# Attention reordered on all engines, with two query buffers and additions in pieces of 512

## The edit

The query buffer qT is doubled and loaded one tile ahead. On TensorE the logits of banks 0 and 1 of the next tile move from the end of a tile to behind score unit 5, and the check stands behind unit 1. On ScalarE the weighting of head 1 is split from its relu, and the second one stands behind the first high part. On GpSimd each addition of 1024 becomes two of 512. On VectorE the second half of the scores comes behind the first eight group maxima. The loops of SyncE and TensorE now hold two tiles.

```diff
--- before.py
+++ after.py
@@ -1205,7 +1205,7 @@
         v = buf("v", [P, 2, TB, D], FP32R)
         ik = buf("ik", [P, SEQ], FP32R)
         iq = buf("iq", [P, 2, IH, P], FP32R)
-        qT = buf("qT", [P, 2, DC, P], FP32R)
+        qT = buf("qT", [P, 2, 2, DC, P], FP32R)
         iwp = buf("iwp", [P, IH])
         iwd = buf("iwd", [P, IH])
         x1t = buf("x1t", [P, D])
@@ -1330,11 +1330,12 @@
                     sp.wait_ge(s_set, at(i * 2))
                 sp.dma_start(iwd[:], d.iw[:, bass.ds(i, 1), :].rearrange("p t h -> p (t h)")).then_inc(iwd_loaded, 16)
 
-            def load_q(i):
+            def load_q(i, parity):
                 i = at(i)
-                if positive(i):
-                    sp.wait_ge(l_done, at(i * NKN))
-                sp.dma_start(f32(qT[:]), d.qT[bass.ds(i, 1), :, :, :, :].rearrange("t p a c q -> (t p) a c q")
+                if not isinstance(i, int) or i > 1:
+                    sp.wait_ge(l_done, at((i - 1) * NKN))
+                sp.dma_start(f32(qT[:, parity, :, :, :]),
+                             d.qT[bass.ds(i, 1), :, :, :, :].rearrange("t p a c q -> (t p) a c q")
                              ).then_inc(q_loaded, 16)
 
             def load_x1(i):
@@ -1348,7 +1349,7 @@
                 sp.wait_ge(x2_set, at(i + 1))
                 sp.dma_start(d.x2[bass.ds(row, P), :], x2t[:]).then_inc(x2_stored, 16)
 
-            def tile(i, b, j, started=2, more=2):
+            def tile(i, b, j, parity, started=2, more=2):
 
                 if j == 0 and started > 0:
                     load_k(b, (0, 1))
@@ -1362,32 +1363,34 @@
                     if j == TB - 2:
                         load_ik(b + 1)
                     load_iq(i + 2)
-                if started > 0:
-                    if j == 0:
-                        load_k(b, (2, 3))
-                    load_q(i)
+                if j == 0 and started > 0:
+                    load_k(b, (2, 3))
+                if started > 0 and more > 0:
+                    load_q(i + 1, 1 - parity)
                 if more > 1:
                     load_iwp(i + 2)
                 if j == 0 and started > 0:
                     load_v(b)
 
             def batch(b, first=False, last=False):
-                tile(b * TB, b, 0, started=0 if first else 2)
-                tile(b * TB + 1, b, 1, started=1 if first else 2)
-                with sp.Fori(2, TB - 2) as j:
-                    tile(b * TB + j, b, None)
-                tile(b * TB + TB - 2, b, TB - 2, more=1 if last else 2)
-                tile(b * TB + TB - 1, b, None, more=0 if last else 2)
+                tile(b * TB, b, 0, 0, started=0 if first else 2)
+                tile(b * TB + 1, b, 1, 1, started=1 if first else 2)
+                with sp.Fori(1, TB // 2 - 1) as pair:
+                    tile(b * TB + 2 * pair, b, None, 0)
+                    tile(b * TB + 2 * pair + 1, b, None, 1)
+                tile(b * TB + TB - 2, b, TB - 2, 0, more=1 if last else 2)
+                tile(b * TB + TB - 1, b, None, 1, more=0 if last else 2)
 
             load_ik(0)
             load_iq(0)
             load_iwp(0)
             load_iwd(0)
-            load_q(0)
+            load_q(0, 0)
             load_k(0, range(NKN))
             load_v(0)
             load_iq(1)
             load_iwp(1)
+            load_q(1, 1)
             batch(0, first=True)
             with sp.Fori(1, BATCH - 1) as b:
                 batch(b)
@@ -1443,7 +1446,8 @@
                                 kc == 0, kc == TB - 1)
                 ins.then_inc(o_done, 1)
 
-            def logits(i, banks):
+            def logits(i, parity, banks):
+                qh, ql = qT[:, parity, 0, :, :], qT[:, parity, 1, :, :]
                 pe.wait_ge(q_loaded, (i + 1) * 16)
                 for n in banks:
                     pe.wait_ge(k_loaded[n], (i // TB + 1) * 64)
@@ -1451,7 +1455,7 @@
                         pe.wait_ge(m_set, i * NKN + n - 1)
                     keys = slice(n * KN, (n + 1) * KN)
                     for c in range(DC):
-                        ins = three(lp[:, n % 2, :], (qT[:, 0, c, :], qT[:, 1, c, :]),
+                        ins = three(lp[:, n % 2, :], (qh[:, c, :], ql[:, c, :]),
                                     (kT[:, 0, c, keys], kT[:, 1, c, keys]), c == 0, c == DC - 1)
                     ins.then_inc(l_done, 1)
 
@@ -1462,20 +1466,22 @@
                     pe.wait_ge(x2_set, i)
                 pe.matmul(op[0:1, KN - 1:KN], off[:], off[:], start=True, stop=True).then_inc(check_done, 1)
 
-            def tile(i, first=False, more=2):
+            def tile(i, parity, first=False, more=2):
 
                 def units(ns):
                     for n in ns:
                         if more > 1:
                             score_unit(i + 1, n)
 
-                units((0,))
+                units((0, 1))
                 if not first:
                     check(i - 1)
-                units((1, 2, 3))
+                units((2, 3, 4))
                 if not first:
-                    logits(i - 1, (2, 3))
-                units((4, 5))
+                    logits(i - 1, 1 - parity, (2, 3))
+                units((5,))
+                if more > 0:
+                    logits(i, parity, (0, 1))
                 if not first:
                     transposes(i - 1, 0)
                 units((6,))
@@ -1488,18 +1494,18 @@
                         transposes(i - 1, c)
                         values(i - 1, c - 1)
                     values(i - 1, NKN - 1)
-                if more > 0:
-                    logits(i, (0, 1))
 
             pe.wait_ge(const_set, 6)
             for n in range(NU):
                 score_unit(0, n)
-            tile(0, first=True)
-            tile(1)
-            with pe.Fori(2, NT - 1) as i:
-                tile(i)
-            tile(NT - 1, more=1)
-            tile(NT, more=0)
+            tile(0, 0, first=True)
+            tile(1, 1)
+            with pe.Fori(1, NT // 2 - 1) as pair:
+                tile(2 * pair, 0)
+                tile(2 * pair + 1, 1)
+            tile(NT - 2, 0)
+            tile(NT - 1, 1, more=1)
+            tile(NT, 0, more=0)
 
         @block.scalar
         def _(act):
@@ -1513,11 +1519,14 @@
                     else:
                         act.wait_ge(s_set, (i - 1) * 2 + half + 1)
                 act.activation(relus[:, head, keys], zp[:, n % 2, :], ACT.Relu).then_inc(relu_set, 1)
-                if head == 1:
+
+            def weight(i, half):
+                keys = slice(half * HALF, (half + 1) * HALF)
+                if half == 0:
                     act.wait_ge(iwp_loaded, (i + 1) * 16)
-                    act.wait_ge(relu_set, i * NU + n + 1)
-                    act.activation(relus[:, 1, keys], relus[:, 1, keys], ACT.Copy,
-                                   scale=iwp[:, 1:2]).then_inc(weighted, 1)
+                act.wait_ge(relu_set, i * NU + UNITS.index((1, half)) + 1)
+                act.activation(relus[:, 1, keys], relus[:, 1, keys], ACT.Copy,
+                               scale=iwp[:, 1:2]).then_inc(weighted, 1)
 
             def high(i, c):
                 act.wait_ge(pt_done, i * NKN + c + 1)
@@ -1545,27 +1554,38 @@
                 act.wait_ge(check_done, i + 1)
                 act.activation(redo[:], op[0:1, KN - 1:KN], ACT.Sign).then_inc(redo_set, 1)
 
+            def relus_of(i, ns):
+                for n in ns:
+                    relu(i, n)
+                    if n == UNITS.index((1, 0)):
+                        weight(i, 0)
+
             def tile(i, parity, first=False, more=2):
                 if not first:
                     left_out(i - 1, sc[:, 1 - parity, :])
                 if more > 1:
-                    relu(i + 1, 0)
+                    relus_of(i + 1, (0,))
                 if not first:
                     check_result(i - 1)
                 if more > 1:
-                    for n in range(1, 5):
-                        relu(i + 1, n)
+                    relus_of(i + 1, range(1, 6))
                 if not first:
                     exponentials(i - 1)
-                for c in range(NKN):
-                    if not first:
-                        high(i - 1, c)
-                    if c > 0 and more > 1:
-                        relu(i + 1, 4 + c)
+                    high(i - 1, 0)
+                if more > 1:
+                    weight(i + 1, 1)
+                    relus_of(i + 1, (6,))
+                if not first:
+                    high(i - 1, 1)
+                if more > 1:
+                    relus_of(i + 1, (7,))
+                if not first:
+                    high(i - 1, 2)
+                    high(i - 1, 3)
 
             act.wait_ge(const_set, 6)
-            for n in range(NU):
-                relu(0, n)
+            relus_of(0, range(NU))
+            weight(0, 1)
             tile(0, 0, first=True)
             tile(1, 1)
             with act.Fori(1, NT // 2 - 1) as pair:
@@ -1598,14 +1618,19 @@
```

(30 more changed lines are left out.)

## The computation

```python
x = x + 0.5 * ffn(layernorm(x))
x = x + attention(layernorm(x))
x = x + 0.5 * ffn(layernorm(x))

def attention(x):                       # x: 4 x 2048 x 256
    Q, K, V = split(x @ w_qkv.T + b_qkv);  Q, K = rope(Q), rope(K)
    iq = (x @ w_iq.T + b_iq).reshape(B, S, 4, 64)
    ik = x @ w_ik.T + b_ik
    iw = x @ w_iw.T + b_iw
    scores = einsum('bhqk,bqh->bqk', relu(einsum('bqhd,bkd->bhqk', iq, ik)), iw)
    mask = top 64 keys of each query by scores
    attn = softmax(Q @ K.T / 16 where mask else -inf)
    return (attn @ V) @ w_o.T + b_o
```

## Baseline

| what | value |
|---|---|
| median of three runs | 3047.7 us (3044.53 to 3049.52) |
| the profiled execution | 3046.54 us, span 3044.7 us |
| TensorE (PE) busy | 2607.9 us (86%) |
| VectorE (DVE) busy | 2318.7 us (76%) |
| ScalarE (ACT) busy | 1589.6 us (52%) |
| GpSimd (POOL) busy | 1465.0 us (48%) |
| a relu on ScalarE, 128x1024 | 1022 ns, 512 of them |
| an addition on GpSimd, 128x1024 | 2381 to 2399 ns, 384 of them |
| mean granted TensorE clock | 0.937 |

### Profiler output for the unedited kernel

How to read it: one execution, slowest core, us unless ns; L and a number is a source line. 1 busy time by engine, 2 the same in 40 slices (tenths; PEclk the granted TensorE clock), 3 DMA queues, 4 the chain that set the end, 5 groups by cost and what they waited for, 6 DMA issues and landing times. The chain is left out here.

```text
span 3044.7 us, 50766 instructions
## 1 busy us (share of the span) xinstructions
PE 2607.9 (86%) x14188; PEld 2101.3 (69%) x14188; DVE 2318.7 (76%) x7838; ACT 1589.6 (52%) x2065; POOL 1465.0 (48%) x972
## 2 busy tenths in 40 slices
PE   4999899899478889788988488888788888799999
PEld 3777777777356777667776367767677766688888
DVE  4677777777278888878888878888788888466666
ACT  2444444544256666556665256666566665244443
POOL 0232232322477777667776367777677775000000
PEclk7999999999789999999999789999899999899999
DMA  3354554544811111321112131111421111121221
GB/s 90 102 152 130 150 150 123 159 135 129 249 28 42 42 42 42 98 96 42 42 42 55 41 121 37 35 42 42 129 75 36 37 42 38 34 63 62 62 62 55
DMA packets 231285, 239.54 MB, mean 79 GB/s; under 512 B 43856, under 2 KB 176976, under 8 KB 230736
## 3 DMA queue, kind: packets, MB, share of 16 engines
q1 hardware_dynamic: 231248, 239.10, 27.5%
HBM read 142.43 MB, written 96.60 MB: 79 GB/s over the span
## 5 line engine op out<-in xcount | busy, mean ns | idle before, releaser
L1515 ACT ACTIVATE relus<-zp 128x1024 f32<-128x1024 f32 x512 | 522.6, 1022 | 351.1 <-PE zp L1420 337.9
L1420 PE MATMUL zp<-ik,iq 128*128 128x512 f32 x2048 | 598.6, 424 | 51.0 <-DMA iq<-iq_scratch 42.4
L1420 PEld LDWEIGHTS zp<-ik,iq 128*128 128x128 f32 x2048 | 377.0, 197 | 177.4 <-ACT relus L1515 68.1
L1431 PE MATMUL pt<-ident,pr 128*128 128x128 f32 x1024 | 186.8, 311 | 172.3 <-ACT pr L1530 142.0
L1405 PE MATMUL op<-v,pTh 128*128 128x256 f32 x1024 | 321.4, 314 | 0.2
L1607 POOL TENSOR_TENSOR u<-u,relus 128x1024 f32<-128x1024 f32 x128 | 305.2, 2385 | 18.9 <-POOL u L1604 0.8
L1604 POOL TENSOR_TENSOR u<-u,relus 128x1024 f32<-128x1024 f32 x128 | 304.8, 2381 | 10.0
L1602 POOL TENSOR_TENSOR u<-u,tie 128x1024 f32<-128x1024 f32 x128 | 307.1, 2399 | 0.0
L1431 PEld LDWEIGHTS pt<-ident,pr 128*128 128x128 f32 x1024 | 127.1, 155 | 256.2 <-ACT pr L1530 169.2
L1406 PE MATMUL op<-v,pTl 128*128 128x256 f32 x1024 | 295.5, 289 | 0.0
L1407 PE MATMUL op<-v,pTh 128*128 128x256 f32 x1024 | 293.8, 287 | 0.0
(11 more groups left out here) (208 smaller groups left out, 7100.2 us busy)
## 6 DMA issues: line engine op xcount, KB each, us to landing
iq<-iq_scratch SPq DMA_DIRECT2D x128, 256.0 KB, 3.9
qT<-qT_scratch SPq DMA_DIRECT2D x64, 256.0 KB, 3.7
kT<-kT_scratch SPq DMA_DIRECT2D x64, 256.0 KB, 4.8
v<-v_scratch SPq DMA_DIRECT2D x32, 512.0 KB, 9.5
xaa<-in_x SPq DMA_DIRECT2D x16, 512.0 KB, 3.6
xra<-in_x SPq DMA_DIRECT2D x16, 512.0 KB, 4.5
csa<-in_cs_t SPq DMA_DIRECT2D x16, 512.0 KB, 3.8
x_scratch<-xoa SPq DMA_DIRECT2D x16, 512.0 KB, 3.2
```

Source lines behind the costliest of these rows:

```text
L1420: ins = pe.matmul(zp[:, n % 2, k * KN:(k + 1) * KN], iq[:, part, head, :], ik[:, keys], start=(part == 0), stop=(part == 1))
L1431: ins = pe.transpose(pt[:, k * P:(k + 1) * P], pr[:, keys], w.ident[:])
L1515: act.activation(relus[:, head, keys], zp[:, n % 2, :], ACT.Relu).then_inc(relu_set, 1)
```

## On the chip

The kernel now needs 3.4% less time.

| | before | after |
|---|---|---|
| median, kernels taken together | 3047.3 us (3044.53 to 3049.52) | 2944.49 us (2942.44 to 2946.93) |
| ratio, with its 95% interval | | 0.9663 (0.9647 to 0.9680) |
| span of the profiled execution | 3044.7 us | 2945.1 us |
| first to last of 64 threshold maxima | 1738.35 us | 1637.59 us |
| VectorE busy | 2318.7 us (76%) | 2304.9 us (78%) |

The change saves 102.8 us. The stretch from the first to the last threshold maximum is 100.76 us shorter, so the gain lies in the attention stage. VectorE has nearly the same work, in less time.

The account below looks back on a forecast made before the run. VectorE, nearly gapless at about 26.2 us a tile, was taken to bound the attention stage. The third mask's 38 us and the qT waits' 32 us made 70 us saved, so 2976 us, range 2925 to 3030 us.

Parts of the forecast that it names:

- The late check: TensorE, attention stage: check starts about 2.6 us behind the threshold instead of 4.2, so VectorE's 1.06 us redo-word gap goes.
- What the third mask gives back: VectorE: third mask waits about 1.1 us, begins 8.4 us behind the threshold instead of 9.0; 38 us for 64 tiles.
- The late queries: TensorE's logits: loading qT a tile earlier removes 26.1 us of waits over some 53 tiles, 32 us in all.
- The clock: TensorE: fewer idle stretches may keep its granted clock up; no size given, left out of the sum.
- GpSimd's additions in halves: GpSimd: split additions cost some tenths of a microsecond a tile, while it idles several.
- The rival: ScalarE and TensorE: banks 2 and 3 and exponentials come 1 us later, or TensorE stalls; about 3075 us, slower 0.08.

## Afterwards

### Why the prediction was right, and where it fell short

The forecast was 2976 us with a range of 2925 to 3030 us; measured were 2944.5 us. The direction and the place were right, the sum of 70 us was 33 us too small, and part of what fitted in it fitted by luck.

The main cause, shown: VectorE was held up by a redo word that came late, since the check on TensorE stood behind logits which waited for a single query buffer, and behind those logits even when the queries were there. With only the query buffer doubled and loaded a tile ahead the kernel took 2983.8 us against 3052.5 us, 68.7 us less; with TensorE's new order added 2952.1 us; the whole change took 2944.5 us against 3047.3 us. A second cause came with TensorE's order: the moved logits fill an idle stretch behind which the granted clock used to fall. Filling that stretch with unused matmuls, on top of the query buffers, saved 14.3 us between the first and the last threshold maximum, and the new order 18.4 us more.

- The late check. The step said that the check, freed from 12 matmuls of logits, lets the redo word come before VectorE wants it. It held: the check began 2.9 us behind the threshold maximum instead of 4.2 us, and VectorE's wait for the word, 84.2 us over 43 tiles from 700 to 2100 us, became 8.5 us in two tiles.
- What the third mask gives back. The mask of the third bank of logits was to wait about 1.1 us and to begin 8.4 us behind the threshold maximum instead of 9.0, 0.6 us a tile or 38 us for 64 tiles. In the tile shown it began 9.3 us behind before and 8.8 us after, with a wait of 1.93 us; such waits came to 78.9 us in 49 tiles. With the queries on time, TensorE's order moved this mask from 9.00 to 8.75 us on average, 0.25 us a tile or 16 us, less than half of the term. That the order was nevertheless worth 31.7 us, near the 38 us, is luck in part: the rest lies behind the third mask, where filling the idle stretch with unused matmuls, which left the mask at 9.02 us, took 14.3 us by the granted clock, which the sum left out.
- The late queries. This term was mis-sized, 32 us where the query buffers alone saved 68.7 us. It spread the 26.1 us that TensorE waited for qT evenly over some 53 tiles, 0.5 us each; the window holds 45, since the attention stage begins only at about 850 us. And the waits are not even: four of the 14 hold 22.8 us, at the starts and ends of the sequences, where the load of qT stood behind others, behind 8 loads of kT in the one kind of tile and behind ik and iq in the other. There a wait of 6.32 us on TensorE became a wait of 10.61 us on VectorE, against 1.06 us in an ordinary tile, because the 12 matmuls behind it ran at half the clock (0.50, 1.2 GHz) and the unit and the check followed. The six steps of this kind in the stage gave 40.1 us with the query buffers alone. The ordinary tiles gave 24.6 us, near the even share, but for a reason that the list does not show: most of their delays were too short for it. In 44 of 55 ordinary tiles the first logits began more than 0.25 us behind the threshold maximum (0.22 us on average with the queries a tile ahead), and the check came 0.32 us earlier on average; 0.12 of the 0.44 us a tile stays open. The few long ones of a wait list should have been looked up before the mean was taken.
- The clock. It was named and left out of the sum. The trace before shows it fall to 0.50 behind 2.19 us in which TensorE idled for the exponentials, though behind only 37 of 62 such stretches, and with that stretch filled with unused matmuls the kernel before took 3026.3 us, 26.2 us less, at a clock of 0.98 in the attention stage instead of 0.93. The Trainium skill, "TensorE: Matmul & The Clock Gate", section "HAM oscillation — how this bites in real kernels", describes a matmul kernel whose clock falls again in every round of a loop, behind its wait for a DMA. The trace agrees that a wait in a loop costs clock, here a wait for ScalarE of 2.19 us, but not in every round: 25 of the 62 kept it.
- GpSimd's additions in halves were to cost some tenths of a microsecond a tile, in slack. GpSimd's busy time rose by 59.1 us over 64 tiles, 0.9 us each, but part of that only fills the short pauses between the old additions: from the first weighting to the last addition of a half of 1024 keys, the median is 9.57 us before and 9.71 us after, some 0.3 us a tile. GpSimd still idled 4.89 us in one tile, so the cost is in slack. The Trainium skill, "GPSIMD Engine Reference", section "3.1 Elementwise — side-by-side cycle accounting", counts a dispatch for each instruction. The busy time agrees: two additions of 512 take 2.54 us together where one of 1024 takes 2.39 us, 0.15 us for one more instruction.
- The rival was that the exponentials and the logits of banks 2 and 3 come later, at about 3075 us. It did not come true, but late exponentials do make the kernel slower. With TensorE's order put back and all else as changed, they stood behind two late relus, TensorE idled 3.10 us for them in one tile, and the kernel took 3098.5 us against 3052.5 us. The orders of ScalarE and TensorE are a pair.

What stays open: whether the edits on ScalarE, GpSimd and VectorE bring anything on top of the other two. 2944.5 and 2952.1 us were not taken together, the intervals of their ratios (0.9647 to 0.9680, 0.9658 to 0.9690) overlap, and the ordinary steps differ by 0.05 us; none of these edits was tried alone. How much of what TensorE's order saved is clock rests on the kernels with unused matmuls alone. Of the 24.6 us that the query buffers saved in the ordinary tiles, some 7 us (0.12 us a tile) are not explained, and the loops over pairs of tiles, which came with the buffers, were not tried without them.

### What to carry to other kernels

A mean over a wait list hides the few long waits, and it is there that a missing buffer costs most: look up the longest of a row, follow it to the engine that sets the pace, and count what it does behind the wait too. Where an engine idles in every round and its order can be changed, move into the gap the work that stands in front of something others wait for; it pays twice, by the shorter wait and by the clock. After a reordering on several engines, test the orders in both directions, added to the old kernel and taken out of the new one: here TensorE's order without the other three had nearly the whole gain (2952.1 us), and the other three without TensorE's were worse than none (3098.5 us against 3052.5 us).

### What the runs showed of the hardware

TensorE's granted clock fell to 0.50 behind an idle stretch of 2.19 us, in a stage where the engine is otherwise busy most of the time (1383 of 1620 us), and was back at 1.00 in the stretch from 1530 us on. It fell behind 37 of 62 idle stretches of the same length and not behind the other 25, so the length of the stretch alone does not decide it. Matmuls into columns that nobody reads, in that gap, kept it up (0.98 instead of 0.93 from 880 to 2500 us) and made the kernel 0.9% faster with all of its own work unchanged. After an idle stretch of 6.32 us twelve matmuls of 512 columns came every 0.43 us instead of every 0.23 us, so that these matmuls took 2.4 us longer, on top of the wait.
